# Softmax denominators once per head and token, inverted in a 128x128 tile and spread by a 0/1 matmul, in a cross-attention kernel

## The diff under test

The denominators of one head and token were the same sum in eight partitions of a 128x512 tile (one for each feature of the head). Now they are summed once: the four blocks of 128 tokens stand below each other in four bands of 32 partitions, with each head's sum in one partition (and again 16 partitions on), so that the tile is 128x128. VectorE takes one reciprocal of it. TensorE then spreads each inverse over its head's eight features with a matmul by a matrix of zeros and ones, back into `den_ps`. ACT copies `o_ps` to SBUF, and VectorE multiplies the two. On ACT the copy stands after `block_k` and `copy_v` of the next group; on TensorE the spreading stands just ahead of `mix`.

```diff
@@ ACT
+            def copy_o(i, u):
+                act.wait_ge(o_mm, nr(i, u) + 1)
+                act.activation(o_sb[:, :], o_ps[:, :], ACT.Copy).then_inc(o_copied, 1)
...
                 if one:
                     block_k(*one)
                     copy_v(*one)
+                copy_o(i, u)
                 residual(i, u)
@@ VectorE
             def quotients(i, u):
                 g = nr(i, u)
                 dve.wait_ge(den_mm, g + 1)
-                c = Chain(dve, norm_chain, 2 * g)
-                halves = [slice(n * GT // 2, (n + 1) * GT // 2) for n in range(2)]
-                for half in halves:
-                    c.link(dve.reciprocal(inv_den[:, half], den_ps[:, half]))
-                dve.wait_ge(o_mm, g + 1)
-                for half in halves:
-                    dve.tensor_tensor(attnT[:, half], o_ps[:, half], inv_den[:, half], ALU.mult).then_inc(norm_done, 1)
+                dve.reciprocal(recip[:, :], den_ps[:, 0:P]).then_inc(rec_done, 1)
+                dve.wait_ge(bc_mm, g + 1)
+                dve.wait_ge(o_copied, g + 1)
+                for n in range(2):
+                    half = slice(n * GT // 2, (n + 1) * GT // 2)
+                    dve.tensor_tensor(attnT[:, half], den_ps[:, half], o_sb[:, half], ALU.mult).then_inc(norm_done, 1)
@@ TensorE
                 for s in range(half * HALF, (half + 1) * HALF):
                     p = ORDER[s]
-                    j, q = p // 2, p % 2
-                    last = pe.matmul(den_ps[32 * j:32 * j + 32, :], cst[:, C_ONES + 32 * q:C_ONES + 32 * q + 32],
-                                     probs[:, p, :], start=(half == 0), stop=(half == 1), skip_group_check=True)
+                    for t in range(NT):
+                        last = pe.matmul(den_ps[32 * t:32 * t + 32, 0:P], cst[:, C_DEN + 32 * p:C_DEN + 32 * p + 32],
+                                         probs[:, p, t * P:(t + 1) * P], start=(s == 0), stop=(s == PAIRS - 1),
+                                         skip_group_check=True)
...
+            def spread_recip(i, u):
+                pe.wait_ge(rec_done, nr(i, u) + 1)
+                for t in range(NT):
+                    last = pe.matmul(den_ps[:, t * P:(t + 1) * P], cst[:, C_SEL + t * P:C_SEL + (t + 1) * P],
+                                     recip[:, :], start=True, stop=True)
+                last.then_inc(bc_mm, 1)
...
                     v_proj(*one)
                     pe.wait_ge(max_done, PAIRS * (g + 2))
+                spread_recip(i, u)
                 mix(i, u, 0)
                 mix(i, u, 1)
```

More of the change, by code:

```diff
@@ L83 @@
 C_MASK = C_DESC + E
-C_COLS = C_MASK + 2
+C_DEN = C_MASK + 2
+C_SEL = C_DEN + PAIRS * 32
+C_COLS = C_SEL + NT * P
 LOOPS = (G - 4) // 2
@@ L148, in build @@
         Vs = [sb(f"Vs{i}", [P, GB, PAIRS, 32]) for i in range(2)]
-        inv_den = sb("inv_den", [P, GT])
+        recip = sb("recip", [P, P])
+        o_sb = sb("o_sb", [P, GT])
         attnT = sb("attnT", [P, GT])
@@ L236, in build @@
         o_mm = sem("o_mm")
-        norm_chain = sem("norm_chain")
+        rec_done = sem("rec_done")
+        bc_mm = sem("bc_mm")
+        o_copied = sem("o_copied")
         norm_done = sem("norm_done")
@@ L1136 @@
     c[:, C_CENTRE:C_CENTRE + P] = np.eye(P) - 1.0 / D
-    for q in range(2):
-        for hh in range(2):
-            first = C_ONES + 32 * q + 16 * q + 8 * hh
-            c[hh * S:(hh + 1) * S, first:first + DK] = 1.0
     c[:, C_DESC:C_DESC + E] = np.arange(E, 0, -1)
@@ L1143 @@
         c[:ROWS, C_MASK + hh] = np.arange(ROWS) // DK % 2 == hh
+    for p in range(PAIRS):
+        for hh in range(2):
+            for again in range(2):
+                c[hh * S:(hh + 1) * S, C_DEN + 32 * p + 16 * again + 2 * p + hh] = 1.0
+    for t in range(NT):
+        for m in range(H):
+            c[32 * t + m, C_SEL + t * P + m * DK:C_SEL + t * P + (m + 1) * DK] = 1.0
     ones = np.zeros((SHIFT_ROWS, PAIRS, GB, 2, S), ml_dtypes.bfloat16)
```

## The program it belongs to

```python
qh = heads(layernorm(x), Wq, bq)            # (B, 16, 64, 8)
kh, vh = heads(ctx, Wk, bk), heads(ctx, Wv, bv)
scores = einsum('bhqd,bhkd->bhqk', qh, kh) / sqrt(8)
attn = softmax(scores, axis=-1)
out = einsum('bhqk,bhkd->bhqd', attn, vh)   # (B, 16, 64, 8)
x = x + out.transpose(0, 2, 1, 3).reshape(B, 64, 128) @ Wo.T + bo
# then a layernorm and the experts; an expert with too many tokens is dropped
```

## Where the time went without the edit

| what | before |
|---|---|
| time, median of 3 runs | 212.84 us (211.41 to 212.86) |
| span of the profiled execution | 210.2 us |
| TensorE matmul busy | 151.2 us (72%) |
| VectorE busy | 157.3 us (75%) |
| ACT busy | 114.9 us (55%) |
| GpSimd busy | 99.8 us (47%) |
| chain that ended last, by engine | PE 32%, DVE 29%, DMA 21% |
| the reciprocals, 16 of 128x256 | 28.1 us, 1758 ns each |

### One profiled run, no edit

One profiled execution on the slowest core, in us unless ns is written; L12 is line 12 of the kernel. 1 busy time (PEld: TensorE's weight loads), 2 busy tenths in 40 slices (PEclk: granted clock), 3 DMA queues, 4 the chain that ended last, 5 costly groups with the idle time before them and its releaser, 6 DMA issues.

```text
span 210.2 us, 6603 instructions
## 1 busy us (share of the span) xinstructions
PE 151.2 (72%) x2696; PEld 106.8 (51%) x2696; DVE 157.3 (75%) x299; ACT 114.9 (55%) x185; POOL 99.8 (47%) x92
## 2 busy tenths in 40 slices
PE   0653608269995899599949994999698659968370
PEld 0322005256574666465745582857565657665260
DVE  3527279934998976979999899859976897378714
ACT  2231382055687546956875595548765945577010
POOL 0393499800599429815993597639543010000000
PEclk9999999666999559969997999569889985799955
DMA  5987977957378576569797688476575830001001
GB/s 182 267 204 177 182 203 176 187 143 144 97 169 218 165 177 157 164 203 196 174 215 204 153 196 257 98 150 162 133 199 135 206 113 3 12 11 53 3 0 50
DMA packets 21662, 31.21 MB, mean 148 GB/s; under 512 B 1996, under 2 KB 16844, under 8 KB 20044
## 3 DMA queue, kind: packets, MB, share of 16 engines
q1 hardware_dynamic: 21160, 30.50, 58.7%
q10 hardware_dynamic: 480, 0.39, 0.8%
HBM read 22.11 MB, written 8.78 MB: 147 GB/s over the span
## 4 chain that ended last, share of the span: by engine, by line
PE 32%; DVE 29%; DMA 21%; POOL 5%; ACT 4%; issue 4%; SPq 3%; DVEq 0%; POOLq 0%; ACTq 0%
DMA Qs<-q_scratch 11%; DVE Qb L683 10%; DVE inv_den L721 8%; PE sc L891 7%; PE den_ps L942 6%; PE st L913 6%; DMA q_scratch<-qp 6%; PE xb L871 5%; DVE neg_max L697 3%; DMA identb<-ident_b 2%; PE xb L899 2%; POOL qp L301 2%; POOL rest_q L299 2%; SPq L351 2%; POOL qp L300 2%
## 5 line engine op out<-in xcount | busy, mean ns | idle before, releaser
L697 DVE TENSOR_REDUCE neg_max<-sc 128x8 f32<-128x512 f32 x64 | 41.5, 686 | 12.9 <-PE sc L891 11.6
L548 ACT ACTIVATE probs<-st 128x512 f32<-128x512 f32 x64 | 36.9, 600 | 24.0 <-PE st L913 24.0
L891 PE MATMUL sc<-Kn,Qb 96*128 96x64 bf16 x512 | 31.7, 216 | 17.6 <-DVE Qb L683 13.6
L891 PEld LDWEIGHTS sc<-Kn,Qb 96*128 96x128 bf16 x512 | 24.8, 113 | 30.6 <-issue 12.0
L721 DVE RECIPROCAL inv_den<-den_ps 128x256 f32<-128x256 f32 x16 | 28.1, 1758 | 11.8 <-PE den_ps L942 11.3
L683 DVE TENSOR_SCALAR Qb<-Qs,cst 96x2048 bf16<-96x2048 bf16 x32 | 34.4, 1134 | 2.9 <-DMA Qs<-q_scratch 2.8
L913 PE MATMUL st<-Qs,Ks 102*128 102x64 bf16 x512 | 29.5, 211 | 7.0 <-DMA Qs<-shift_scratch 6.1
L566 ACT ACTIVATE Ks<-Kn,cst 96x4096 bf16<-96x4096 bf16 x8 | 29.6, 3703 | 0.8 <-ACT shiftT L585 0.8
L913 PEld LDWEIGHTS st<-Qs,Ks 102*128 102x128 bf16 x512 | 23.4, 110 | 11.7 <-DMA Qs<-shift_scratch 4.6
L299 POOL TENSOR_TENSOR rest_q<-qf,qp 128x512 f32<-128x512 f32 x7 | 8.1, 1154 | 35.9 <-ACT qp L542 35.9
L956 PE MATMUL sc<-wts,attnT 128*128 128x136 f32 x64 | 14.7, 311 | 9.2 <-DVE attnT L724 8.4
(11 more groups left out here) (79 smaller groups left out, 225.5 us busy)
## 6 DMA issues: line engine op xcount, KB each, us to landing
k_scratch<-kp SPq DMA_DIRECT2D x8, 384.0 KB, 3.7
q_scratch<-qp SPq DMA_DIRECT2D x8, 384.0 KB, 3.2
Kn<-k_scratch SPq DMA_DIRECT2D x8, 384.0 KB, 5.3
Qs<-q_scratch SPq DMA_DIRECT2D x8, 384.0 KB, 5.0
xin<-x_nat SPq DMA_DIRECT2D x8, 256.0 KB, 4.4
ctx_k<-ctx_t SPq DMA_DIRECT2D x8, 256.0 KB, 4.8
ctx_v<-ctx_t SPq DMA_DIRECT2D x8, 256.0 KB, 3.9
xT<-x_t SPq DMA_DIRECT2D x8, 256.0 KB, 3.1
```

Source lines behind the costliest of these rows:

```text
L548: act.activation(probs[:, ORDER[s], :], st[s % 2][:, :], ACT.Exp, scale=SCALE).then_inc(exp_done, 1)
L697: dve.tensor_reduce(neg_max[:, :, p], sc[p % 2][:, :].rearrange("q (b k) -> q b k", k=S), AX.X, ALU.max, negate=True).then_inc(max_done, 1)
L891: last = pe.matmul(sc[p % 2][:, b * S:(b + 1) * S], Qb[:, p, b, :, :], Kn[u][:, p, b * S:(b + 1) * S], start=True, stop=True)
```

## Forecast, written ahead of the run

It took the handover on in-order VectorE, from products to the masked queries that release the next group's scores, to bound each group. 12.5 + 3.6 - 0.9 = 15.2 us slower gave 228 us, range 220 to 237.

## Measured

The kernel now needs 6.0% more time.

The changed kernel took 226.78 us (median of 6 runs, 224.26 to 229.14), the kernel before, beside it, 212.29 us (211.41 to 212.86). The ratio is 1.060, with a 95% interval of 1.055 to 1.065: slower by 6%. Ratios leave out the runs of a slower state that some executions fall into, so they can differ from the ratio of the medians; the profiled run of the changed kernel (228.94 us, span 227.1 us) and that of the variant with copy and spreading ahead (221.36 us) are among the slower ones.

A forecast was written before the change was run, and what follows sets the result against it.

The forecast's parts named there:

- The copy sets the product's start, 4.1 us later: At each group's handover, products wait for ACT's copy behind masked keys and values copy: start about 107.4 rather than 103.29.
- The reciprocal falls to 0.9 us, and none of the work on TensorE and VectorE sets the start: VectorE's two reciprocals fall from 3.55 to 0.9 us; neither they, the denominator matmuls nor the spreading set the product's start.
- About 1.6 us a step comes back, as queries and keys overlap less with GpSimd: On VectorE after the product: 1.0 us back in the queries' half that releases the scores, 0.6 us in the keys.
- its rival: Nearly all GpSimd overlap goes, giving back 2.3 + 0.9 us a step; query-load slack takes the rest; about 213 us.
- Net 2.5 us for each of five groups, 1.8 us for each of the next two: Loss per group after what comes back: 12.5 us over five groups, 3.6 us over two with a shorter ACT queue.
- The last group, 0.9 us saved: In the last group of 512 tokens the change was to save 0.9 us, taken off the total.

## Looking back

### Why the prediction came out near the measured time

The main cause, shown: the new ACT copy of the weighted values stands behind ACT's half of the masked keys and the copy of the values, and the product that needs it holds up VectorE's in-order list. Moved ahead of those two, with all else as changed, the kernel took 216.14 us instead of 226.78; put at that place in the kernel before, with nothing else changed but the product reading the copy, it took 229.51 us.

- **"The copy sets the product's start, 4.1 us later": right.** The product started 7.78 us behind the start of the reciprocal, 3.59 us before the change, a difference of 4.2 us. The copy took 0.60 us (0.63 forecast) and ended at 114.49 us, the product started at 114.59 us. In all, products waited 45.3 us for it, in seven steps of eight. In the last step, where ACT has no keys to mask, the spread inverses came last.
- **"The reciprocal falls to 0.9 us, and none of the work on TensorE and VectorE sets the start": right.** It took 0.96 us. With 3.55 us of reciprocals and the copy alone the product started equally late, 7.78 us. The shortening freed VectorE time that nothing waited for.
- **"About 1.6 us a step comes back, as queries and keys overlap less with GpSimd": the wrong size, and not from GpSimd alone.** VectorE got back more than that. The four query passes took 2.73 us in every full step, as low as in a step without GpSimd, and the keys 1.35 instead of 2.23 us; in the step that the forecast was worked out on, VectorE took 4.68 us from the product's start to the end of the queries instead of 8.13, which is 3.45 us back. That is the size the prediction gave to its rival, which would have ended near 213 us. It did not, because TensorE was then the one to wait for: the chain that ended last ran in that step through its mix (the matmuls that project the product and add the residual). TensorE had stood 3.41 us empty, its granted clock in the mix was 0.50 (1.2 GHz) instead of 1.00, and the first scores started 4.92 us behind the product instead of 6.08, only 1.2 us back. Four of the seven delayed mixes ran at the lower clock, at 0.66 us for a pair of matmuls instead of 0.40. In the other three the first scores came 2.65 us and 0.2 us nearer to the product, and once 0.5 us farther from it.
- **"Net 2.5 us for each of five groups, 1.8 us for each of the next two": 6.4 us instead of 12.5, and 6.6 us instead of 3.6.** This is from reciprocal to reciprocal. In the five steps the products came 21.7 us late in sum, and 15.3 us of that were back by the next reciprocals. Of these, 10.9 us came in two steps in which TensorE's mean granted clock behind the product had been 0.73 before and was 0.88 and 1.00 after the change. So a part of what came back is the clock, which the forecast had no term for; how much was not separated. In the next two steps the products came 2.7 and 2.5 us late, and in the second the work behind the product, with the mix at 0.50, took 2.2 us more.
- **"The last group, 0.9 us saved": 3.3 us, and then lost again.** From the last reciprocal to the last operation it was 9.5 us, and 12.8 us before; before the change this mix had run at the lower clock, 0.66 us for a pair, and after it at 0.40. Behind the last operation the span went on for 4.9 us instead of 1.8, with a load of instructions that the kernel before does not have there. All five traces with the change's TensorE code have this load and 4.6 to 5.0 us, and all three without that code have 1.8 us and no load. That the end waits for the load is read from this agreement; no run took it away.
- **A term was left out: the constants.** They grow from 169 to 553 KB, loaded ahead of what the first groups need, and the first matrix behind them landed 3.0 us later. The first reciprocal started at 62.12 instead of 58.02 us, 4.1 us later; in a second trace of the changed kernel it was 2.7 us later. The kernel before with the wider constants alone was slower by 1.6% (1.011 to 1.022), and by 1.3 us in the medians of all runs.

In the traces the sum is 4.1 us at the start, 6.4 + 6.6 = 13.0 us in the seven steps, 3.3 us saved in the last group and 3.1 us lost at the end, 16.9 us, the difference of the two spans; the prediction had 0 + 12.5 + 3.6 - 0.9 = 15.2 us, and the medians differ by 14.5 us. The copy's wait was foreseen, with its place and its size. That the total came so near is in part luck: two terms that were not foreseen, the start and the end, and two late groups sized too low made up for five groups sized too high and a last group that saved more.

With the copy moved ahead the change still lost 2.8% (1.6 to 4.1). Its trace is 5.3 us longer than that of the kernel before: 3.0 us at the start, 2.5 us in the seven steps, 3.3 us saved in the last group and 3.1 us lost at the end. In the steps the product waited for the inverses that TensorE spread behind the projection of the values. With the spreading put ahead of that projection the product started 1.1 us sooner, and the kernel was no faster (1.041, 1.027 to 1.055): the masked queries then waited 9.4 us for their load, against 5.5 us with the copy moved alone and 2.8 us before the change. Loading the new constants later took nothing off (215.67 us): the first matrix landed 3.0 us sooner, but by the first reciprocal that was gone. What the start and the end are worth by themselves stays open, as no run removed either from the changed kernel.

### What to carry to other kernels

A copy that takes work from another engine delays its consumer by what stands ahead of it in the copying engine's list, and not by its own length alone: here 0.60 us of copy stood behind 3.70 + 1.30 = 5.0 us of other work in nearly every step. Before an operation is shortened, look for what its consumer waits for last; here the reciprocal could be 0.96 or 3.55 us long with the product starting at the same time. A constant that replaces arithmetic has to be loaded, and code that replaces it has to be loaded too: here the first matrix landed 3.0 us later, and the end of the program came 3.1 us later behind its last operation. A total that fits does not show that its terms do: here several were off, in opposite directions.

### What the runs showed of the hardware that was not expected

The same product of 128x256 halves took 0.76 us for the pair when one input lay in PSUM, also beside GpSimd work (114.59 us in the changed kernel, with GpSimd busy until 115.54). With both inputs in SBUF it took 1.57 us beside GpSimd work and 0.76 us when GpSimd was idle. The Trainium skill's page "SBUF — State Buffer", section "Who interferes with whom", says that a VectorE instruction with two SBUF inputs contends with a GpSimd instruction that reads SBUF, and one with at most one SBUF input (outside the two-port modes) does not; these numbers agree.

The four passes of the masked queries, which read and write SBUF, took 5.08 us beside GpSimd work and 2.73 us beside none, and one of GpSimd's operations, `kp` from `kf`, took 2.14 us beside VectorE's and 1.15 us without. So the delay put the two engines' work side by side less often, and a slower kernel showed faster instructions on both.
